# Recommendation tower: ids spread over the partitions by TensorE, eleven tables selected and fifteen gathered

## The chip, the cores and the metric

One core of one Trainium2 chip. The metric is the device time of one execution in microseconds (us), the median of three runs.

## The reference

512 samples; 26 embedding tables of 1,000 to 125,000 rows by 128 columns; per sample one row is taken from each, all pairwise dot products of the 26 rows and one dense row are formed, and a network of three layers follows. All is float32.

```python
e = jnp.stack([tbl_0[ids[:, 0]], ..., tbl_25[ids[:, 25]]], axis=1)      # 512 x 26 x 128
T = jnp.concatenate([r_dense[:, None, :], e], axis=1)                   # 512 x 27 x 128
z = jnp.einsum('bnd,bmd->bnm', T, T)[:, iu0, iu1]                       # 351 pairs, n < m
h = jnp.concatenate([z, r_dense], axis=1)                               # 512 x 479
h = jnp.maximum(h @ W_top1 + b_top1, 0.0)                               # 512
h = jnp.maximum(h @ W_top2 + b_top2, 0.0)                               # 256
y = h @ W_top3                                                          # 512 x 1
```

## The kernel before

Twelve small tables (at most 1250 rows) are selected: each is loaded whole as 8 or 10 chunks of 125 rows, VectorE compares the 512 ids, which a DMA has written to all partitions, with the row numbers, and TensorE multiplies the table's chunk, split by ScalarE and VectorE in a high and a low part, with that one-hot matrix. The 14 other tables are gathered by GpSimd with one indirect DMA for each table and each tile of 128 samples, 56 in all; TensorE transposes what lands in groups of up to four tables ("rows"), four groups a tile, sixteen in all. ScalarE copies both kinds to featT. Then come, tile by tile, the products of pairs (four batches a tile, P0 to P3), their packing by VectorE and ScalarE, a transpose (pairsT), and for each two tiles the layers; the dense part of layer 1 is a step of its own. All engines walk through one list, the schedule, which interleaves these steps, so that a row group whose gathers haven't landed holds TensorE at its place in the list.

Of the kernel before, what the change touches and what calls it, by code (L numbers as in the profile page):

```python
# [6 lines left out]
P = 128  # L7
B = 512
# [8 lines left out]


SELECT_PARTS = 125
SELECTED_COUNT = 12  # L20
SELECTED = sorted((f for f in range(TABLES) if ROWS[f] <= 1250), key=lambda f: ROWS[f])[:SELECTED_COUNT]
GATHERED = [f for f in range(TABLES) if f not in SELECTED]
PLACES = [ROWS[f] // SELECT_PARTS for f in SELECTED]
# [2 lines left out]
ROW0_AT = {n: at for at, n in enumerate(sorted(set(PLACES)))}  # L26
GROUP = 4
GROUPS = -(-len(GATHERED) // GROUP)
GATHERS_IN_SELECTION = 50


SLOTS = 32
# [40 lines left out]
DENSE_CHUNK = PAIR_CHUNKS  # L73
CHUNKS1 = PAIR_CHUNKS + 1

WARM_UP_PRODUCTS = 11
ONEHOTS = 12
IDS_BUFFERS = 3
PART_BUFFERS = 3
AHEAD = 2  # L80

# [39 lines left out]
def schedule():  # L121

    order = [("keep_warm", WARM_UP_PRODUCTS)]
    for k in range(SELECTED_COUNT):
        if k == 1:
            order.append(("dense_high", 0))  # L130
        order += [("select", k), ("rows", 1 if k >= ROWS_BEHIND else 0)]

    P0, P1, P2, P3 = ([("products", BATCHES * t + n) for n in range(BATCHES)] for t in range(TILES))
    row = ("rows", 1)
    order += [
        ("weights_in", 0), ("dense_low", 0),
        P0[0], ("select_late", 0), row, ("weights_in", 1),
        P0[1], ("select_late", 1), row,
        P0[2], P0[3], ("pack", 0), P1[0], row,
        P1[1], ("pack_act", 0), ("weights_in", 2), row, ("pairsT", 0),  # L140
        P1[2], ("dense", 0), row,
        P1[3], ("pack", 1),
        P2[0], ("pack_act", 1), ("pairsT", 1),
        P2[1], ("layer1", 0),
        P2[2], P2[3], ("pack", 2),
        P3[0], ("pack_act", 2), P3[1], ("pairsT", 2),
        P3[2], P3[3], ("pack", 3), ("pack_act", 3), ("layer2", 0), ("dense", 1),
        ("pairsT", 3), ("scores", 0), ("layer1", 1), ("keep_warm", 3), ("layer2", 1), ("keep_warm", 2), ("scores", 1),
    ]
    group = 0  # L150
    for step, n in order:
        if step == "rows":
            for group in range(group, group + n):
                yield step, group
            group += n > 0
        else:
            yield step, n
# [6 lines left out]
def build(nc, idx, ids_by_table, dense_t, tables, w1, w2, b2, w3, out):  # L164
    fp32, fp32r, i32 = mybir.dt.float32, mybir.dt.float32r, mybir.dt.int32
    ALU, ACT = mybir.AluOpType, mybir.ActivationFunctionType

    with ExitStack() as ctx:
        def sb(name, shape, dt=fp32):
            return ctx.enter_context(nc.sbuf_tensor(name, shape, dt))  # L170

        def sem(name):
            return ctx.enter_context(nc.semaphore(name))

        idx_sb = sb("idx_sb", [P, TILES, TABLES], i32)
        ids_all = sb("ids_all", [P, IDS_BUFFERS, B], i32)
        ids_rel = sb("ids_rel", [P, IDS_BUFFERS, B])
        minus_row0 = sb("minus_row0", [P, len(ROW0_AT)])
        partition = sb("partition", [P, 1])
        identity = sb("identity", [P, P])  # L180
# [8 lines left out]
        dense_h = sb("dense_h", [P, B], fp32r)  # L189
        dense_l = sb("dense_l", [P, B], fp32r)  # L190
        products = sb("products", [P, 2, MOVING, SLOTS])
        narrow = sb("narrow", [P, NARROW, SLOTS])
        packed = sb("packed", [P, 2, PACKED])
        pairs_h = sb("pairs_h", [P, PAIR_CHUNKS, SAMPLES], fp32r)
# [17 lines left out]
        gram = ctx.enter_context(nc.psum_tensor("gram", [P, GRAM_BANKS, 512], fp32))  # L212

        idx_landed = sem("idx_landed")
        ids_landed = [sem(f"ids_landed{k}") for k in range(IDS_BUFFERS)]
        first_places_landed = sem("first_places_landed")
        raw_landed = [sem(f"raw_landed{k}") for k in range(RAW_BUFFERS)]
        dense_landed = sem("dense_landed")
# [3 lines left out]
        identity_ready = sem("identity_ready")  # L222
        partition_ready = sem("partition_ready")
        row0_ready = sem("row0_ready")
        ids_rel_done = sem("ids_rel_done")
# [81 lines left out]

        @block.sync
        def _(sp):
            for n in range(LOADS):  # L310
                buf = n % RAW_BUFFERS
                if n < SELECTED_COUNT:
                    if n >= IDS_BUFFERS:
                        sp.wait_ge(ids_rel_done, n - IDS_BUFFERS + 1)
                    sp.dma_start(ids_all[:, n % IDS_BUFFERS, :], ids_by_table[n:n + 1, :].broadcast_to([P, B])
                                 ).then_inc(ids_landed[n % IDS_BUFFERS], 16)
                if n == 0:
                    for dst, src in table_parts(0, end=DIRECT):
                        sp.dma_start(dst, src).then_inc(first_places_landed, 16)
                    continue  # L320
                if n >= RAW_BUFFERS:
                    sp.wait_ge(load_low, n - RAW_BUFFERS + 1)
                if n == RAW_BUFFERS:
                    sp.wait_ge(chunk_selected, DIRECT)
                if n < SELECTED_COUNT:
                    for dst, src in table_parts(n):
                        sp.dma_start(dst, src).then_inc(raw_landed[buf], 16)
                elif n < SELECTED_COUNT + 2:
                    half = W1_HALVES[n - SELECTED_COUNT]
                    sp.dma_start(raw[:, buf, 0:WEIGHT_COLS], w1[:, WEIGHT_COLS * half:WEIGHT_COLS * (half + 1)]  # L330
                                 ).then_inc(raw_landed[buf], 16)
                else:
                    sp.dma_start(raw[:, buf, 0:N1 * HIDDEN2], w2).then_inc(raw_landed[buf], 16)
                if n == 1:
                    sp.dma_start(denseT[:], dense_t).then_inc(dense_landed, 16)
            for at, x in enumerate((b2, w3)):
                sp.dma_start(b2_w3[:, at, :], x.rearrange("o (c p) -> p (o c)", p=P), allow_slow_non_contiguous=True
                             ).then_inc(b2_w3_landed, 16)
            out_by_pair = out.rearrange("(t b) o -> t o b", b=SAMPLES)
            for n in range(PAIRS):  # L340
                sp.wait_ge(y_done, n + 1)
                sp.dma_start(out_by_pair[n], y_row[:, SAMPLES * n:SAMPLES * (n + 1)]).then_inc(stored[n], 16)
            for n in range(PAIRS):
                sp.wait_ge(stored[n], 16)
# [43 lines left out]
        def _(act):  # L388
# [8 lines left out]

            def ids_in(k):
                buf, at = k % IDS_BUFFERS, ROW0_AT[PLACES[k]]
                act.wait_ge(ids_landed[buf], 16 * (k // IDS_BUFFERS + 1))  # L400
                if k >= IDS_BUFFERS:
                    act.wait_ge(onehot_built, CHUNK0[k - IDS_BUFFERS + 1])
                nc.scalar.activation(ids_rel[0:SELECT_PARTS, buf, :], ids_all[0:SELECT_PARTS, buf, :], ACT.Identity,  # L403
                                     bias=minus_row0[0:SELECT_PARTS, at:at + 1]).then_inc(ids_rel_done, 1)

            act.dma_start(idx_sb[:], idx.rearrange("p (t f) -> p t f", t=TILES)).then_inc(idx_landed, 16)
# [68 lines left out]
        def _(dve):  # L475
# [10 lines left out]
            def build_onehots(k, places):  # L486
                for c in places:
                    n = CHUNK0[k] + c
                    if n >= ONEHOTS:
# [5 lines left out]
            nc.vector.memset(packed[:, :, BIAS_AT:], 0.0).then_inc(packed_set, 1)  # L495
            dve.wait_ge(packed_set, 1)
            nc.vector.memset(packed[:, :, BIAS_AT:BIAS_AT + 1], 1.0).then_inc(packed_set, 1)
            nc.vector.memset(featT[:].rearrange("p t g b s -> p (t g b) s")[:, :, FEATURES:SLOTS], 0.0
                             ).then_inc(padding_set, 1)
            for step, n in SCHEDULE:  # L500
                if step == "select":
                    dve.wait_ge(ids_rel_done, n + 1)
# [58 lines left out]
        def _(pe):  # L561
# [5 lines left out]
            for step, n in SCHEDULE:  # L567
                if step == "keep_warm":
# [7 lines left out]
                    warm = rowsT[:, 0, :] if groups_turned == 0 else gram[:, 0, 0:P]  # L576
                    for _ in range(n):
                        nc.tensor.matmul(warm, identity[:], identity[:], start=True, stop=True)  # L578
                elif step == "select":
                    if n >= 1:  # L580
                        pe.wait_ge(load_low, n + 1)
# [2 lines left out]
                    for c in range(PLACES[n]):  # L584
# [8 lines left out]
                        if m < DIRECT:  # L593
                            nc.tensor.matmul(dst, raw[0:SELECT_PARTS, 0, D * c:D * (c + 1)], hot.bitcast(fp32),
                                             start=(c == 0), stop=False).then_inc(chunk_selected, 1)
                        else:
                            nc.tensor.matmul(dst, table_h[0:SELECT_PARTS, n % PART_BUFFERS, c, :], hot,  # L597
                                             start=(c == 0), stop=False)
                            nc.tensor.matmul(dst, table_l[0:SELECT_PARTS, n % PART_BUFFERS, c, :], hot,  # L599
                                             start=False, stop=(c == PLACES[n] - 1)).then_inc(chunk_selected, 1)  # L600
                elif step == "select_late":
                    if n == 0:
                        pe.wait_ge(selected_copied, SELECTED_COUNT - 1)
                    for c in late_places(n):
                        hot = onehot[0:SELECT_PARTS, (CHUNK0[-2] + c) % ONEHOTS, EARLY:B]
                        dst = sums[:, SELECTED_COUNT % 2, EARLY:B]
                        for part in (table_h, table_l):
                            last = nc.tensor.matmul(
                                dst, part[0:SELECT_PARTS, (SELECTED_COUNT - 1) % PART_BUFFERS, c, :], hot,
                                start=(c == 0 and part is table_h), stop=(c == PLACES[-1] - 1 and part is table_l))  # L610
# [12 lines left out]
                elif step == "products":  # L623
                    t, batch = divmod(n, BATCHES)
                    if n == 0:
                        pe.wait_ge(selected_copied, SELECTED_COUNT)
                        pe.wait_ge(dense_copied, 1)
                        pe.wait_ge(padding_set, 1)
                    if n == BATCHES * EARLY // P:
                        pe.wait_ge(late_copied, 1)  # L630
                    if batch == 0:
# [13 lines left out]
                elif step == "dense":  # L645
# [8 lines left out]
                    for u in range(N1):  # L654
                        w_h, w_l = (x[:, DENSE_CHUNK, P * u:P * (u + 1)] for x in (w1_h, w1_l))
                        for part, (left, right) in enumerate(((w_h, d_h), (w_l, d_h), (w_h, d_l))):
                            nc.tensor.matmul(layer1_block(u), left, right, start=(part == 0 and u % BLOCKS == 0),  # L657
                                             stop=False)
# [13 lines left out]
                elif step == "layer1":  # L672
# [3 lines left out]
                    for g in range(BANKS1):  # L676
                        blocks = range(BLOCKS * g, BLOCKS * (g + 1))
                        for u in blocks:
                            for c in range(PAIR_CHUNKS):
                                for w in (w1_h, w1_l):  # L680
                                    nc.tensor.matmul(layer1_block(u), w[:, c, P * u:P * (u + 1)], pairs_h[:, c, :],  # L681
                                                     start=False, stop=False)
                        pe.wait_ge(pairs_low, PAIR_TILES * (n + 1))
                        for u in blocks:
                            for c in range(PAIR_CHUNKS):
                                last = nc.tensor.matmul(layer1_block(u), w1_h[:, c, P * u:P * (u + 1)], pairs_l[:, c, :],  # L686
                                                        start=False,
                                                        stop=(u == blocks[-1] and c == PAIR_CHUNKS - 1))
                        last.then_inc(h1_summed, 1)
                elif step == "layer2":  # L690
# [6 lines left out]
                    for g in range(BANKS1):  # L697
                        units = range(BLOCKS * g, BLOCKS * (g + 1))
                        pe.wait_ge(h1_high, BANKS1 * n + g + 1)
                        for u in units:  # L700
                            for o in range(N2):
                                for w in (w2_h, w2_l):
                                    nc.tensor.matmul(hidden2(o), w[:, u, P * o:P * (o + 1)], h1T_h[:, u, :],  # L703
                                                     start=(u == 0 and w is w2_h), stop=False)
# [59 lines left out]
```

## Time and profile before

| | before |
|---|---|
| median of 3 runs (lowest to highest) | 128.72 us (127.56 to 129.69) |
| profiled execution's own time | 128.72 us |
| its span in the profile | 126.9 us |
| TensorE matmul busy | 107.9 us, 85% |
| VectorE / ScalarE / GpSimd busy | 85.2 / 71.4 / 66.0 us |
| DMA | 15.79 MB |
| mean granted TensorE clock | 0.973 of full speed |

The span is the stretch from the first to the last instruction of the profiled execution; the time is measured outside of it, and is 1.8 us longer here. A matmul line that says x105 counts merged instructions; matmuls overlap, so the step from one start to the next is shorter than the duration of one.

### The profile page before, as it was taken

How to read it: one execution, taken by the hardware profiler on the slowest of the kernel's cores; microseconds unless marked ns; L12 is line 12 of the kernel's file. 1: busy time of each engine (PE TensorE's matmuls, PEld its weight loads, DVE VectorE, ACT ScalarE, POOL GpSimd, SP SyncE). 2: the span in 40 equal slices, each digit the busy share in tenths (PEclk: the TensorE clock that was granted, in tenths of full speed). 3: DMA queues.
4: the chain of work that ended last, by engine and by line, in shares of the span. 5: the costliest groups of instructions: out<-in, count | busy, mean ns of one | idle time of the engine just before them, and what ended most of it. 6: DMA issues, size and time to landing. Idle time of an engine off the chain costs nothing. (4 is left out here: it accounts for less than half of the span.)

```text
span 126.9 us, 2665 instructions
## 1 busy us (share of the span) xinstructions
PE 107.9 (85%) x1000; PEld 90.5 (71%) x1000; DVE 85.2 (67%) x209; ACT 71.4 (56%) x133; POOL 66.0 (52%) x63
## 2 busy tenths in 40 slices
PE   4979679969969696999999979629967996999993
PEld 4935468848848484888888959408956995997990
DVE  5287599997899969699970675742258259961221
ACT  2445599868768383845637848564265157532311
POOL 2388778888888888788887877773000000000000
PEclk9999999999999999999999999985599999999999
DMA  3999999999999999626531112221000000000000
GB/s 64 282 292 282 277 270 266 263 242 242 239 236 246 255 235 197 220 53 203 170 76 44 47 41 62 54 54 41 0 5 3 0 5 0 5 0 0 5 0 0
DMA packets 6802, 15.79 MB, mean 124 GB/s; under 512 B 2219, under 2 KB 2346, under 8 KB 6790
## 3 DMA queue, kind: packets, MB, share of 16 engines
q1 hardware_dynamic: 4700, 11.58, 36.1%
q0 software_dynamic: 1792, 3.67, 11.4%
q10 hardware_dynamic: 298, 0.37, 1.1%
q8 instruction: 8, 0.13, 0.4%
q14 instruction: 4, 0.03, 0.1%
HBM read 15.62 MB, written 0.00 MB: 123 GB/s over the span
## 5 line engine op out<-in xcount | busy, mean ns | idle before, releaser
L366 POOL DMA_INDIRECT rows<-tbl,idx_sb x56 | 65.2, 1164 | 20.0 <-issue 8.8
L597 PE MATMUL sums<-onehot,table_h 125*128 125x512 f32 (+1 forms) x105 | 41.0, 394 | 2.1 <-DVE onehot L491 2.1
L491 DVE TENSOR_SCALAR onehot<-ids_rel 125x512 fp32r<-125x512 f32 x108 | 39.1, 429 | 2.4 <-ACT ids_rel L403 2.2
L599 PE MATMUL sums<-onehot,table_l 125*128 125x512 f32 (+1 forms) x105 | 39.6, 381 | 0.0
L597 PEld LDWEIGHTS sums<-onehot,table_h 125*128 125x128 f32 x105 | 19.7, 188 | 6.5 <-DVE onehot L491 2.3
L599 PEld LDWEIGHTS sums<-onehot,table_l 125*128 125x128 f32 x105 | 19.8, 188 | 3.6 <-issue 0.2
L440 ACT COPY featT<-rowsT 128x512 f32<-128x512 f32 (+1 forms) x16 | 16.1, 1004 | 10.6 <-PE rowsT L620 10.6
L424 ACT COPY featT<-sums 128x512 f32<-128x512 f32 (+1 forms) x12 | 12.5, 1041 | 13.5 <-PE sums L599 13.5
L483 DVE TENSOR_TENSOR table_l<-raw,table_h 125x1280 fp32r<-125x1280 f32 (+2 forms) x12 | 15.8, 1319 | 6.2 <-ACT table_h L396 3.8
L620 PE MATMUL rowsT<-identity,rows 128*128 128x128 f32 x56 | 12.0, 293 | 9.0 <-DMA rows<-tbl,idx_sb 7.0
L641 PE MATMUL gram<-featT 128*64 128x52 f32 x512 | 17.6, 228 | 0.2 <-ACT featT L424 0.2
L641 PEld LDWEIGHTS gram<-featT 128*64 128x64 f32 x512 | 16.4, 143 | 1.9 <-issue 1.1
L620 PEld LDWEIGHTS rowsT<-identity,rows 128*128 128x128 f32 x56 | 7.4, 143 | 13.2 <-DMA rows<-tbl,idx_sb 11.7
L378 DVE COPY products<-gram 32x208 f32<-32x208 f32 x32 | 12.0, 376 | 7.1 <-PE gram L641 6.6
L396 ACT CAST table_h<-raw 125x1280 fp32r<-125x1280 f32 (+2 forms) x12 | 13.5, 1127 | 4.0 <-DMA raw<-tbl 4.0
L378 ACT COPY products<-gram 32x208 f32<-32x208 f32 x32 | 10.3, 322 | 5.2 <-PE gram L641 5.0
L403 ACT ACTIVATE ids_rel<-ids_all,minus_row 125x512 f32<-125x512 int32 x12 | 8.6, 717 | 2.2 <-DMA ids_all<-ids_by_table 2.2
L549 DVE SCALAR_TENSOR_TENSOR onehot<-sums,onehot 128x512 fp32r<-128x512 f32 x4 | 2.8, 692 | 7.9 <-ACT onehot L462 7.9
L578 PE MATMUL rowsT<-identity 128*128 128x128 f32 x22 | 5.0, 426 | 1.6 <-POOL identity L352 1.6
L462 ACT ACTIVATE onehot<-sums 128x512 fp32r<-128x512 f32 x4 | 2.4, 598 | 6.8 <-PE sums L686 6.8
L681 PE MATMUL sums<-pairs_h,w_h 128*128 128x256 f32 x24 | 6.1, 292 | 0.0
L578 PEld LDWEIGHTS rowsT<-identity 128*128 128x128 f32 x22 | 4.8, 331 | 1.6 <-POOL identity L352 1.6
(62 smaller groups left out, 108.5 us busy)
## 6 DMA issues: line engine op xcount, KB each, us to landing
raw<-tbl SPq DMA_DIRECT2D x6, 560.0 KB
ids_all<-ids_by_table SPq DMA_DIRECT2D x12, 256.0 KB, 9.0
raw<-tbl SPq DMA_DIRECT2D x5, 448.0 KB
raw<-w SPq DMA_DIRECT2D x3, 512.0 KB
rows<-tbl,idx_sb POOLq DMA_INDIRECT x56, 6.5
raw<-tbl SPq DMA_DIRECT2D x6, 65.0 KB
raw<-tbl ACTq DMA_DIRECT2D x1, 280.0 KB
raw<-tbl SPq DMA_DIRECT2D x5, 52.0 KB
```

Of the source, the lines that this page charges most:

```text
L366: pool.indirect_dma_start(rows[:, t % 2, s, :], None, tables[f], bass.IndirectOffsetOnAxis(ap=idx_sb[:, t, f:f + 1], axis=0)).then_inc(row ...
L378: last = copy(products[rows_of_b, t % 2, :, BATCH * batch:BATCH * (batch + 1)], src)
L396: nc.scalar.copy(high, raw[0:parts, n % RAW_BUFFERS, first:cols]).then_inc(load_high, 1)
L424: nc.scalar.copy(slot_view(SELECT_SLOT0 + n, samples), by_sample(sums[:, n % 2, samples])).then_inc(selected_copied, 1)
L440: nc.scalar.copy(dst.rearrange("p g b f -> p f b g"), rowsT[:, 0:len(slots), :].rearrange("p f (b g) -> p f b g", b=FOUR)).then_inc(rows_c ...
L483: nc.vector.tensor_tensor(low, raw[0:parts, n % RAW_BUFFERS, first:cols], high.bitcast(fp32), ALU.subtract).then_inc(load_low, 1)
L491: nc.vector.tensor_scalar(onehot[0:SELECT_PARTS, n % ONEHOTS, :], ids_rel[0:SELECT_PARTS, k % IDS_BUFFERS, :], float(c), None, ALU.is_equa ...
L578: nc.tensor.matmul(warm, identity[:], identity[:], start=True, stop=True)
L597: nc.tensor.matmul(dst, table_h[0:SELECT_PARTS, n % PART_BUFFERS, c, :], hot, start=(c == 0), stop=False)
L599: nc.tensor.matmul(dst, table_l[0:SELECT_PARTS, n % PART_BUFFERS, c, :], hot, start=False, stop=(c == PLACES[n] - 1)).then_inc(chunk_selec ...
L620: last = nc.tensor.transpose(rowsT[:, i, :], rows[:, t % 2, s, :], identity[:])
L641: last = nc.tensor.matmul(dst.rearrange("p (b j) -> p b j", b=TWO), two.rearrange("p b s -> p (b s)"), two[:, :, 1:FEATURES], start=True, ...
```

## The change

The ids of the selected tables are no longer written to all partitions by DMA, one load of 256 KB a table. One load brings them to 11 partitions, VectorE casts them, and for each table TensorE multiplies a one-row selector (a column of the identity, repeated) with them, which leaves the ids of that table on all partitions in a bank of PSUM that the products use later; ScalarE reads them there. The first four are made in the warm-up, whose products go from 11 to 9, the others three tables ahead. Eleven tables are selected in place of twelve, so fifteen are gathered: 60 gathers, still four groups a tile (the last now of three tables). Ten row groups lie within the selection (before eleven), six behind it (before five); these six are put later in the list, between later steps. The load of the dense input and its copy come later.

```diff
-SELECTED_COUNT = 12
+SELECTED_COUNT = 11
...
-GATHERS_IN_SELECTION = 50
+GATHERS_IN_SELECTION = 54
...
-WARM_UP_PRODUCTS = 11
+WARM_UP_PRODUCTS = 5, 4
...
+SPREAD_BANKS = 4
...
-    order = [("keep_warm", WARM_UP_PRODUCTS)]
+    order = [("keep_warm", WARM_UP_PRODUCTS[0])] + [("spread_ids", k) for k in range(SPREAD_BANKS)]
+    order.append(("keep_warm", WARM_UP_PRODUCTS[1]))
     for k in range(SELECTED_COUNT):
-        if k == 1:
+        if k == 4:
             order.append(("dense_high", 0))
+        if SPREAD_BANKS <= k + 3 < SELECTED_COUNT:
+            order.append(("spread_ids", k + 3))
         order += [("select", k), ("rows", 1 if k >= ROWS_BEHIND else 0)]
...
         P0[0], ("select_late", 0), row, ("weights_in", 1),
         P0[1], ("select_late", 1), row,
-        P0[2], P0[3], ("pack", 0), P1[0], row,
+        P0[2], P0[3], ("pack", 0), P1[0],
         P1[1], ("pack_act", 0), ("weights_in", 2), row, ("pairsT", 0),
-        P1[2], ("dense", 0), row,
-        P1[3], ("pack", 1),
+        P1[2], ("dense", 0),
+        P1[3], ("pack", 1), row,
         P2[0], ("pack_act", 1), ("pairsT", 1),
-        P2[1], ("layer1", 0),
-        P2[2], P2[3], ("pack", 2),
+        P2[1], ("layer1", 0), row,
+        P2[2], P2[3], ("pack", 2), row,
         P3[0], ("pack_act", 2), P3[1], ("pairsT", 2),
...
# SyncE
+            sp.dma_start(ids_rows[:], ids_by_table).then_inc(ids_rows_landed, 16)
...
-                if n < SELECTED_COUNT:
-                    if n >= IDS_BUFFERS:
-                        sp.wait_ge(ids_rel_done, n - IDS_BUFFERS + 1)
-                    sp.dma_start(ids_all[:, n % IDS_BUFFERS, :], ids_by_table[n:n + 1, :].broadcast_to([P, B])
-                                 ).then_inc(ids_landed[n % IDS_BUFFERS], 16)
...
-                if n == 1:
+                if n == 3:
                     sp.dma_start(denseT[:], dense_t).then_inc(dense_landed, 16)
# ScalarE, ids_in
-                act.wait_ge(ids_landed[buf], 16 * (k // IDS_BUFFERS + 1))
+                act.wait_ge(ids_spread, k + 1)
+                ids = gram[0:SELECT_PARTS, k % SPREAD_BANKS, :]
...
-                nc.scalar.activation(ids_rel[0:SELECT_PARTS, buf, :], ids_all[0:SELECT_PARTS, buf, :], ACT.Identity,
+                nc.scalar.activation(ids_rel[0:SELECT_PARTS, buf, :], ids, ACT.Identity,
# VectorE, ahead of its list
+            dve.wait_ge(identity_ready, 1)
+            nc.vector.tensor_copy(ones_at[:], identity[0:SELECTED_COUNT, 0:SELECTED_COUNT]).then_inc(ones_ready, 1)
...
+            dve.wait_ge(ids_rows_landed, 16)
+            nc.vector.tensor_copy(ids_rows_r[:], ids_rows[:]).then_inc(ids_rows_ready, 1)
# TensorE
+                elif step == "spread_ids":
+                    if n == 0:
+                        pe.wait_ge(ones_ready, 1)
+                        pe.wait_ge(ids_rows_ready, 1)
+                    if n >= SPREAD_BANKS:
+                        pe.wait_ge(ids_rel_done, n - SPREAD_BANKS + 1)
+                    nc.tensor.matmul(gram[:, n % SPREAD_BANKS, :], ones_at[:, n:n + 1].broadcast_to([SELECTED_COUNT, P]),
+                                     ids_rows_r[:], start=True, stop=True).then_inc(ids_spread, 1)
...
# TensorE, first products
+                        pe.wait_ge(ids_rel_done, SELECTED_COUNT)
```

## Rows read from the trace of the kernel before

**Rows 1.** The page's costliest groups: instructions | busy, mean ns | idle before, releaser.

```profile
L366 POOL DMA_INDIRECT rows<-tbl,idx_sb x56 | 65.2, 1164 | 20.0 <-issue 8.8
L620 PE MATMUL rowsT<-identity,rows 128*128 128x128 f32 x56 | 12.0, 293 | 9.0 <-DMA rows<-tbl,idx_sb 7.0
```

**Rows 2.** Timeline: start, duration (us), instructions; end of selection, last gather.

```profile
63.77 0.39 PE L599 MATMUL sums<-onehot,table_l 125*128 125x512 f32 x1
64.00 0.39 PE L597 MATMUL sums<-onehot,table_h 125*128 125x512 f32 x1
...
68.07 0.29 PE L599 MATMUL sums<-onehot,table_l 125*128 125x256 f32 x1
...
85.78 1.05 POOL L366 DMA_INDIRECT rows<-tbl,idx_sb  x1 [0.30 <-issue]
```

**Rows 3.** Timeline of TensorE behind the last gather, then one window's busy times, clock.

```profile
102.04 3.94 PE L641 MATMUL gram<-featT 128*64 128x52 f32 x128
...
82.00:90.00 8.00, 5.37 (x52) 4.25 (x49) 3.28 (x6) 4.62 (x15) 3.88 (x4) 0.68 0.15 41
```

More of the change, by code:

```diff
@@ L175, in build @@
         idx_sb = sb("idx_sb", [P, TILES, TABLES], i32)
-        ids_all = sb("ids_all", [P, IDS_BUFFERS, B], i32)
         ids_rel = sb("ids_rel", [P, IDS_BUFFERS, B])
@@ L191, in build @@
         products = sb("products", [P, 2, MOVING, SLOTS])
+        ids_rows = sb("ids_rows", [SELECTED_COUNT, B], i32)
+        ids_rows_r = sb("ids_rows_r", [SELECTED_COUNT, B], fp32r)
+        ones_at = sb("ones_at", [SELECTED_COUNT, SELECTED_COUNT], fp32r)
         narrow = sb("narrow", [P, NARROW, SLOTS])
@@ L214, in build @@
         idx_landed = sem("idx_landed")
-        ids_landed = [sem(f"ids_landed{k}") for k in range(IDS_BUFFERS)]
+        ids_rows_landed = sem("ids_rows_landed")
+        ids_rows_ready = sem("ids_rows_ready")
+        ones_ready = sem("ones_ready")
+        ids_spread = sem("ids_spread")
         first_places_landed = sem("first_places_landed")
```

## The prediction

> Up to 87 us the kernel is bound by the gathers. GpSimd issues 56 of them back to back, 1.16 us each and 0.3 us between them [rows 1], the last at 85.8 us [rows 2], and the row groups, which sit early in the list, hold TensorE for them: 9.0 us idle ahead of the row transposes [rows 1], and around the last of them the granted clock is only 0.68 [rows 3]. Behind the last gather TensorE still has P2, P3 and both layers to do, about 38 us.
>
> What the change takes away: one selected table, 20 products at a step of 0.23 us, about 4.6 us of TensorE [rows 2], and the 12 loads of 256 KB for the ids, 3.1 of 15.8 MB, which compete with the gathers' landings. It adds 11 short products (2.5 us, partly in place of warm-up) and four gathers, up to 4 x 1.46 = 5.9 us on GpSimd [rows 1]. What it moves matters most: the last row group now stands ahead of P3 alone, with P2 and the first layer 1 ahead of it. So the later gathers are covered by work that used to stand behind them.
>
> The sum: the selection ends near 62 us in place of 68. The last gather is issued at 87 to 91 us and lands some 2.5 us later. TensorE, with a few short waits left, reaches the last row group at 92 to 95 us. The first products of P3, inside the batch run that began at 102.0, stood near 104 us [rows 3]; they come near 96. The 23 us behind them stay: a span near 119, and with the 1.8 us between span and time, 121 us.
>
> The strongest way to the other side: TensorE stays tied to GpSimd through to the last group, the four gathers shift all 38 us behind them, and nothing is covered: 128.7 + 5.9 = 134.6 us. It needs the moved groups to give nothing, which the order of the list makes unlikely. A clock that falls again in the waits would cost 2 to 3 us, not the sign.
>
> I predict 121.0 us, range 117.0 to 125.0; faster by over 2%: 0.93, within 2%: 0.05, slower by over 2%: 0.02.

## The result and the profile after

The changed kernel takes 120.61 us (median of 12 runs, 118.95 to 123.24), the kernel before 128.69 us (12 runs, 127.16 to 129.69). The ratio is 0.937, with a 95% interval of 0.931 to 0.942. The profiled execution took 119.24 us, with a span of 117.4 us and a mean granted clock of 1.0. Some executions of a kernel take a few per cent longer than its others, and the ratios leave these out: of the changed kernel seven count (118.95 to 120.62 us, median 120.09), of the kernel below with early row groups one (129.24 us) and of the one with ids by DMA two (121.34 and 121.64 us), too few for an interval.

The lines of the page after that answer to [rows 1], of the same two groups (instructions | busy, mean ns | idle before, releaser), with its clock line and the gathers' DMA line (the last number is the median from issue to landing; before it was 6.5 us):

```profile
PEclk9999999999999999999999999999999999999999
...
L373 POOL DMA_INDIRECT rows<-tbl,idx_sb x60 | 67.6, 1126 | 19.5 <-issue 8.8
L640 PE MATMUL rowsT<-identity,rows 128*128 128x128 f32 x60 | 10.2, 279 | 3.2 <-DMA rows<-tbl,idx_sb 3.2
...
rows<-tbl,idx_sb POOLq DMA_INDIRECT x60, 3.0
```

GpSimd issues as closely as before, four times more. TensorE's idle time ahead of the row transposes is 3.2 us in place of 9.0 (the waits for gathers in it 3.2 in place of 7.0), and the clock doesn't fall. The timeline of TensorE after (start, duration), which answers to [rows 2] and [rows 3]: the end of the selection, the waits, the last two row groups and the first products of P3 (x32 is one batch, so x64 is two).

```profile
62.20 0.28 PE L619 MATMUL sums<-onehot,table_l 125*128 125x256 f32 x1
...
66.65 0.33 PE L640 MATMUL rowsT<-identity,rows 128*128 128x128 f32 x1 [0.62 <-DMA rows<-tbl,idx_sb]
...
70.36 0.33 PE L640 MATMUL rowsT<-identity,rows 128*128 128x128 f32 x1 [0.81 <-DMA rows<-tbl,idx_sb]
71.08 0.33 PE L640 MATMUL rowsT<-identity,rows 128*128 128x128 f32 x1 [0.39 <-DMA rows<-tbl,idx_sb]
...
77.12 0.33 PE L640 MATMUL rowsT<-identity,rows 128*128 128x128 f32 x1 [1.37 <-DMA rows<-tbl,idx_sb]
...
90.73 0.60 PE L640 MATMUL rowsT<-identity,rows 128*128 128x128 f32 x4
91.26 2.08 PE L662 MATMUL gram<-featT 128*64 128x52 f32 x64
93.26 0.55 PE L640 MATMUL rowsT<-identity,rows 128*128 128x128 f32 x3
94.92 2.08 PE L662 MATMUL gram<-featT 128*64 128x52 f32 x64 [1.11 <-ACT featT L448]
```

The last gather, from GpSimd's timeline, and the window that answers to the last of [rows 3]:

```profile
87.67 0.94 POOL L373 DMA_INDIRECT rows<-tbl,idx_sb  x1 [0.30 <-issue]
...
82.00:90.00 8.00, 6.39 (x99) 6.01 (x98) 4.81 (x17) 4.37 (x15) 5.09 (x6) 1.00 0.20 53
```

The last gather is issued 1.9 us later than before (87.67, before 85.78). The last two row groups, at 90.73 and 93.26 us, wait for no gather at all. In 82 to 90 us TensorE was busy for 5.37 us at a clock of 0.68; now it is for 6.39 us at the full one.

For comparison, the same stretch of the kernel before: its clock line, TensorE's waits for gathers (total, times, longest), the end of its last such wait, its last row group, and the window of 86 to 92 us.

```profile
PEclk9999999999999999999999999985599999999999
PE rowsT L620 <- DMA rows<-tbl,idx_sb: 7.0, 9, 1.3
...
85.83 0.47 PE L620 MATMUL rowsT<-identity,rows 128*128 128x128 f32 x1 [0.98 <-DMA rows<-tbl,idx_sb]
...
91.49 0.52 PE L620 MATMUL rowsT<-identity,rows 128*128 128x128 f32 x2
91.94 2.08 PE L641 MATMUL gram<-featT 128*64 128x52 f32 x64
...
86.00:92.00 6.00, 6.00 (x52) 5.35 (x53) 1.31 (x4) 1.98 (x4) 0.82 (x1) 0.52 0.07 22
```

The last wait for a gather ended at 85.83 us, with 41.1 us of work behind it (of 126.9). The last row group, at 91.49 us, waited for none: the products ahead of it took longer than its gathers needed to land. Of the 7.0 us of waits for gathers 4.6 lie behind the end of the selection (68.36 us).

### The profile page after: what moved, and what is told of

It reads as the page before. It is cut to its first block, busy times and chain, and to the rows that moved or that the text cites. A ratio compares the mean times of both kernels' runs of the same rounds, so it can differ in the third digit from the quotient of the medians.

```text
span 117.4 us, 2625 instructions
## 1 busy us (share of the span) xinstructions
PE 106.2 (90%) x991; PEld 87.2 (74%) x991; DVE 80.2 (68%) x200; ACT 68.1 (58%) x130; POOL 68.3 (58%) x67
## 4 chain that ended last, share of the span: by engine, by line
PE 77%; issue 7%; DMA 5%; DVE 4%; POOL 2%; ACT 1%; POOLq 1%; DVEq 0%
PE sums L617 18%; PE sums L619 17%; PE gram L662 9%; PE sums L702 5%; DMA rows<-tbl,idx_sb 5%; PE gram L597 4%; PE rowsT L640 4%; PE sums L614 4%; PE sums L678 3%; PE sums L707 2%; POOL rows L373 2%; DVE featT L508 2%; PE rowsT L724 2%; PE rowsT L590 2%; PE mlpT L724 2%
## 5 line engine op out<-in xcount | busy, mean ns | idle before, releaser
L373 POOL DMA_INDIRECT rows<-tbl,idx_sb x60 | 67.6, 1126 | 19.5 <-issue 8.8
L617 PE MATMUL sums<-onehot,table_h 125*128 125x512 f32 (+1 forms) x95 | 37.1, 394 | 0.0
L499 DVE TENSOR_SCALAR onehot<-ids_rel 125x512 fp32r<-125x512 f32 x98 | 35.1, 428 | 1.7 <-ACT ids_rel L411 1.7
L619 PE MATMUL sums<-onehot,table_l 125*128 125x512 f32 (+1 forms) x95 | 35.7, 380 | 0.0
L432 ACT COPY featT<-sums 128x512 f32<-128x512 f32 (+1 forms) x11 | 11.4, 1038 | 18.5 <-PE sums L619 18.5
L619 PEld LDWEIGHTS sums<-onehot,table_l 125*128 125x128 f32 x95 | 17.9, 189 | 3.3 <-issue 0.2
L491 DVE TENSOR_TENSOR table_l<-raw,table_h 125x1024 fp32r<-125x1024 f32 (+2 forms) x11 | 14.3, 1304 | 5.8 <-ACT table_h L403 5.8
L403 ACT CAST table_h<-raw 125x1024 fp32r<-125x1024 f32 (+2 forms) x11 | 12.3, 1114 | 1.2 <-DMA raw<-tbl 1.2
L411 ACT ACTIVATE ids_rel<-gram,minus_row 125x512 f32<-125x512 f32 x11 | 7.5, 682 | 1.8 <-PE gram L597 1.8
L491 DVE TENSOR_TENSOR w_l<-raw,w_h 128x1024 fp32r<-128x1024 f32 x2 | 2.5, 1226 | 6.1 <-ACT w_h L403 6.1
L597 PE MATMUL gram<-ids_rows_r,ones_at 11*128 11x512 f32 x11 | 5.5, 554 | 0.7 <-DVE ids_rows_r L511 0.7
```

What stands on the lines that cost most here:

```text
L373: pool.indirect_dma_start(rows[:, t % 2, s, :], None, tables[f], bass.IndirectOffsetOnAxis(ap=idx_sb[:, t, f:f + 1], axis=0)).then_inc(row ...
L403: nc.scalar.copy(high, raw[0:parts, n % RAW_BUFFERS, first:cols]).then_inc(load_high, 1)
L432: nc.scalar.copy(slot_view(SELECT_SLOT0 + n, samples), by_sample(sums[:, n % 2, samples])).then_inc(selected_copied, 1)
L491: nc.vector.tensor_tensor(low, raw[0:parts, n % RAW_BUFFERS, first:cols], high.bitcast(fp32), ALU.subtract).then_inc(load_low, 1)
L499: nc.vector.tensor_scalar(onehot[0:SELECT_PARTS, n % ONEHOTS, :], ids_rel[0:SELECT_PARTS, k % IDS_BUFFERS, :], float(c), None, ALU.is_equa ...
```

## The experiments

The change has three separable parts: which tables are selected, how the ids get to the partitions, and where the row groups stand. The first four runs shared the runs of the kernel before (128.61 us), the last two had their own (129.26 us).

| kernel | tables selected | ids by | row groups | median us (lowest to highest) | ratio, 95% interval |
|---|---|---|---|---|---|
| before | 12 | DMA | early | 128.61 (127.63 to 129.96) | 1 |
| late row groups alone | 12 | DMA | late | 120.58 (120.17 to 122.86) | 0.940 (0.929 to 0.950) |
| twelve tables | 12 | TensorE | late | 120.34 (120.22 to 122.75) | 0.937 (0.926 to 0.948) |
| ids by DMA | 11 | DMA | late | 122.69 (121.34 to 124.03) | none; medians 0.954 |
| row groups early again | 11 | TensorE | early | 132.41 (129.24 to 134.72) | none; medians 1.030 |
| after | 11 | TensorE | late | 120.61 (118.95 to 123.24) | 0.937 (0.931 to 0.942), own runs |

### Late row groups alone

```diff
--- before
-        P0[0], ("select_late", 0), row, ("weights_in", 1),
+        P0[0], ("select_late", 0), ("weights_in", 1),
...
-        P0[2], P0[3], ("pack", 0), P1[0], row,
+        P0[2], P0[3], ("pack", 0), P1[0],
...
-        P1[2], ("dense", 0), row,
-        P1[3], ("pack", 1),
+        P1[2], ("dense", 0),
+        P1[3], ("pack", 1), row,
...
-        P2[1], ("layer1", 0),
-        P2[2], P2[3], ("pack", 2),
+        P2[1], ("layer1", 0), row,
+        P2[2], P2[3], ("pack", 2), row,
```

> The kernel before with its last five row groups moved to the later places in the list; twelve tables and the id loads by DMA stay. Theory 1, the later row groups are the main cause: they take away the waits for gathers and the stretch at the low clock behind the selection, which ends near 68.3 us as before; TensorE then needs some 28 us to the first products of P3 and 22.5 us behind them, 119.5 us of span and about 121.5 us of time, most of the whole gain. Theory 2, the earlier end of the selection (68.4 to 62.2 us, by the table cut and the ids off the DMA) is the main cause: the order alone gives the rest, 3.5 us, about 125 us of time.

Measured: 120.58 us, 8.0 us less than before and the same as the whole change. Its span is 118.4 us. TensorE's timeline: end of the selection, one row group between, the last one, and P3.

```profile
66.74 0.28 PE L599 MATMUL sums<-onehot,table_l 125*128 125x256 f32 x1
...
82.62 0.66 PE L620 MATMUL rowsT<-identity,rows 128*128 128x128 f32 x4
...
94.44 0.44 PE L620 MATMUL rowsT<-identity,rows 128*128 128x128 f32 x2
95.88 2.08 PE L641 MATMUL gram<-featT 128*64 128x52 f32 x64 [1.01 <-ACT featT L440]
```

Theory 1 holds: the selection ends only 1.3 us earlier than before, and from there to the first products of P3 it takes 28.9 us (95.88 - 67.02). Before it took 35.7 us (104.0 - 68.36, where P3 starts halfway in the run of four batches at 102.04). Behind the selection no row group waits for a gather any more (4.6 us before), and its clock stays full. Its DMA traffic is that of before (15.79 MB), and its gathers even land later (median 7.7 us), so neither the table cut nor the spreading is needed for the gain, nor the later load of the dense input, which this kernel hasn't either. In the profiled execution GpSimd issued its last gather at 83.21 us, 2.6 us earlier than before. This isn't where the gain comes from: the kernel with twelve tables below issues its last one at 85.56 us, as before, and is as fast.

### Row groups early again

```diff
--- after
-        P0[2], P0[3], ("pack", 0), P1[0],
+        P0[2], P0[3], ("pack", 0), P1[0], row,
...
-        P1[2], ("dense", 0),
-        P1[3], ("pack", 1), row,
+        P1[2], ("dense", 0), row, row,
+        P1[3], ("pack", 1),
...
-        P2[1], ("layer1", 0), row,
-        P2[2], P2[3], ("pack", 2), row,
+        P2[1], ("layer1", 0),
+        P2[2], P2[3], ("pack", 2),
```

> The changed kernel with its six row groups behind the selection back at the early places, the sixth right behind the fifth; eleven tables and the ids by TensorE stay. Theory 1: TensorE reaches the last group with nothing but P0 and half of P1 done, stands still for gathers that are issued until 88.6 us, and has some 35 us left behind them: span near 125 us, time near 127 us, and a fall of the granted clock is likely. Theory 2: the early end of the selection is kept, so most of the gain too: 123 to 124 us of time.

Measured: 132.41 us by the median. Its four executions took 129.24, 132.39, 132.43 and 134.72 us; the kernel before took 127.63 to 129.96 us. So all of the gain is gone, and the time is beyond both theories even by the fastest execution; that the kernel is slower than before isn't shown, as 129.24 us lies in the range of before. The profiled execution is the one of 132.43 us. Its clock line, the end of its selection, its last gather and the last row group:

```profile
PEclk9999999999999999999999999559555899999999
```

```profile
61.08 0.28 PE L619 MATMUL sums<-onehot,table_l 125*128 125x256 f32 x1
...
92.28 0.47 PE L640 MATMUL rowsT<-identity,rows 128*128 128x128 f32 x1 [0.97 <-DMA rows<-tbl,idx_sb]
92.68 3.66 PE L662 MATMUL gram<-featT 128*64 128x52 f32 x64
```

```profile
89.75 0.94 POOL L373 DMA_INDIRECT rows<-tbl,idx_sb  x1 [0.30 <-issue]
```

The selection ends at 61 us, 7 us earlier than before, and none of it is left: the row groups hold TensorE until the last gather has landed at 92.3 us, and 38 us stand behind that (before 35 us, from 91.5 to 126.9). Theory 2 falls with this run, and theory 1 has the path right and the time too low. The clock is the likeliest reason: its mean is 0.61 over 82 to 98 us in this execution, with 11.4 us of TensorE's work in there. No run shows how much it cost.

### Twelve tables

```diff
--- after
-SELECTED_COUNT = 11
+SELECTED_COUNT = 12
-GATHERS_IN_SELECTION = 54
+GATHERS_IN_SELECTION = 50
...
-        P0[0], ("select_late", 0), row, ("weights_in", 1),
+        P0[0], ("select_late", 0), ("weights_in", 1),
```

> The changed kernel with twelve tables selected and fourteen gathered; ids by TensorE and late row groups stay. Theory 1: the twelfth table's 20 products (4.6 us) push the end of the selection to about 67 us, but the waits for gathers behind it (about 4 us in the changed kernel) go away in exchange, so that 0 to 2 us are lost: 120.6 to 122.5 us of time. Theory 2: all of it is lost, 125 us.

Measured: 120.34 us, the same as with eleven. Theory 1 holds, and its lowest forecast (120.6 us) was still 0.3 us too high. The profiled execution had a spell at the low clock near 90 us and took 122.69 us, so that its late part isn't compared. Up to there its timeline shows the exchange: the selection ends at 68.1 us, 5.7 us later than with eleven, but in TensorE's list of waits there is no wait of a row transpose for a gather at all, against 3.2 us after. With the full clock throughout, its executions took 120.22, 120.25 and 120.34 us and those of the changed kernel 118.95, 119.24 and 119.70 us. At the same clock the table cut may thus be worth 1.0 us. The medians hide this, as most executions of the changed kernel had a lower mean clock.

### Ids by DMA

The kernel after, with the id loads and ScalarE's reads of before and without the spreading products (warm-up 11 in one piece). Of its edit only the main lines are shown.

```diff
--- after
+                if n < SELECTED_COUNT:
+                    if n >= IDS_BUFFERS:
+                        sp.wait_ge(ids_rel_done, n - IDS_BUFFERS + 1)
+                    sp.dma_start(ids_all[:, n % IDS_BUFFERS, :], ids_by_table[n:n + 1, :].broadcast_to([P, B])
+                                 ).then_inc(ids_landed[n % IDS_BUFFERS], 16)
...
-                act.wait_ge(ids_spread, k + 1)
-                ids = gram[0:SELECT_PARTS, k % SPREAD_BANKS, :]
+                act.wait_ge(ids_landed[buf], 16 * (k // IDS_BUFFERS + 1))
+                ids = ids_all[0:SELECT_PARTS, buf, :]
```

> The changed kernel with the ids written to all partitions by DMA again, one load of 256 KB a table, and without the spreading products; eleven tables and late row groups stay. Theory 1: the gathers land late again within the selection (median near 6 us in place of 3.0) and its row groups wait for them, which moves the end of the selection by 1 to 2 us, of which the waits behind it take some back: 121 to 122 us of time. Theory 2: the DMA load is what held the selection up, it ends 3 us or more later: 123.5 us or more.

Measured: 122.69 us, 2.1 us more than the changed kernel by the medians of all executions. The two of which the ratio could be formed took 121.34 and 121.64 us, 1.4 us more than the changed kernel's 120.09 us and within theory 1 (121 to 122). TensorE's waits, in total, times and longest, and the gathers' DMA line:

```profile
PE rowsT L624 <- DMA rows<-tbl,idx_sb: 6.0, 7, 1.5
PE sums L601 <- DVE onehot L495: 2.8, 4, 1.4
```

```profile
rows<-tbl,idx_sb POOLq DMA_INDIRECT x60, 6.0
```

The gathers land at 6.0 us in place of 3.0, the row groups wait 6.0 us in place of 3.2, and the selection ends at 64.4 us in place of 62.5. Theory 1 also has the selection's end right (1.9 us later), and theory 2 falls. With fifteen tables gathered the spreading is worth between 1 and 2 us, from two executions; with fourteen (late row groups alone against twelve tables, 120.58 and 120.34 us) nothing that can be measured.

### Filled waits

The kernel before with work put in the waits of its last four row groups, to part the waits from the low clock.

```diff
--- before
+                        if n >= 12:
+                            for _ in range(4):
+                                nc.tensor.matmul(rowsT[:, i, :], identity[:], identity[:], start=True, stop=True)
                         pe.wait_ge(rows_landed[s], 16 * (t + 1))
```

> The kernel before with four idle products of the identity ahead of each gathered table's wait in the last four row groups, so that TensorE works on in those waits; nothing is moved and nothing more is computed. It parts the two things that the later row groups may have taken away. If the waits alone cost the time (theory 1a), the granted clock stays at 1.0 and the time stays within 1 us of 128.6. If the low clock behind them is the larger part (theory 1b), as the dense products suggest in part (2.7 us at the low clock, 1.6 us in the changed kernel), the time falls by 4 us or more. My estimate lies between: 2 to 2.5 us are the clock, so about 126.5 us, with the gathers' last at 85 to 86 us as before.

Measured: 133.37 us (132.52 to 134.29), ratio 1.035 (1.023 to 1.047): all three forecasts missed. The waits for gathers shrank to 1.0 us, but each group of four tables now took 4.1 us. Half of one such group in TensorE's timeline (x8 are the records of four idle products, two each), and below it the windows of a later stretch (busy us of TensorE, its loads, VectorE, ScalarE and GpSimd, then the granted clock):

```profile
85.64 1.16 PE L621 MATMUL rowsT<-identity 128*128 128x128 f32 x8
86.63 0.27 PE L623 MATMUL rowsT<-identity,rows 128*128 128x128 f32 x1
86.74 1.06 PE L621 MATMUL rowsT<-identity 128*128 128x128 f32 x8
87.64 0.27 PE L623 MATMUL rowsT<-identity,rows 128*128 128x128 f32 x1
```

```profile
99.00:102.00 3.00, 3.00 (x40) 2.73 (x41) 1.90 (x5) 1.12 (x3) 0.00 (x0) 0.66 0.01 3
102.00:104.00 2.00, 2.00 (x14) 2.00 (x14) 0.00 (x0) 0.00 (x0) 0.00 (x0) 0.66 0.00 0
104.00:106.00 2.00, 2.00 (x19) 2.00 (x18) 0.69 (x1) 0.60 (x1) 0.00 (x0) 1.00 0.00 0
```

The clock, full at 82 to 90 us here, fell at 99 to 104 us instead. So the run doesn't part the two terms. It shows that idle products of this length bring nothing: four of them take 0.9 us ahead of each gathered table, also where there was less to wait for, so the products behind the last group started at 94.87 us in place of 91.94, and the clock fell later.

### Row groups later still

```diff
--- after
-        P0[0], ("select_late", 0), row, ("weights_in", 1),
+        P0[0], ("select_late", 0), ("weights_in", 1),
...
-        P0[2], P0[3], ("pack", 0), P1[0],
-        P1[1], ("pack_act", 0), ("weights_in", 2), row, ("pairsT", 0),
-        P1[2], ("dense", 0),
-        P1[3], ("pack", 1), row,
+        P0[2], P0[3], ("pack", 0), P1[0], row,
+        P1[1], ("pack_act", 0), ("weights_in", 2), ("pairsT", 0),
+        P1[2], ("dense", 0), row,
+        P1[3], ("pack", 1),
...
-        P2[1], ("layer1", 0), row,
+        P2[1], row, ("layer1", 0), row,
```

> The changed kernel with four of its six late row groups later by one to three steps. Theory A: the table cut gave nothing, although it ends the selection 4.5 us earlier than the late row groups alone do, because TensorE then comes too early to the row groups and waits 3.2 us for gathers; with the groups later these waits go and 2 to 3 us come back, down to a bound set by the last gather (landed at 90 us, then 1.1 us of copy and 22.5 us): 117.5 to 118.6 us of time. Theory B: the tail is bound by something else (copies and packing on VectorE and ScalarE), and the time stays at 120.6 us.

Measured: 119.91 us (119.11 to 120.07), ratio 0.928 (0.919 to 0.937), between the theories; its interval overlaps that of the changed kernel, so that a gain isn't shown. TensorE's waits:

```profile
PE mlpT L690 <- issue: 2.3, 2, 1.6
PE mlpT L690 <- DVE packed L391: 2.0, 1, 2.0
...
PE rowsT L640 <- DMA rows<-tbl,idx_sb: 1.5, 3, 0.9
```

The waits for gathers fell from 3.2 to 1.5 us, but those ahead of the transposes of the packed pairs (mlpT) grew from 2.3 to 4.3 us (for 2.3 of these the profile names no releaser), and a spell at the low clock followed (0.65 in 84 to 88 us). So the waits that ate the table cut's gain can be moved but came back as another one. Theory A fits in that these waits shrink with later groups; that the time comes back with them it had wrong.

## Why the prediction was right

The time, 120.61 us, is 0.4 us from the forecast 121.0, and the main cause is the one that it named.

**The main cause is the place of the last row groups in the list.** The kernel before with this reordering alone, twelve tables and the ids by DMA, took 120.58 us, against 128.61 us before: all of the gain. The changed kernel with its row groups back at the early places took 129.24 us at best and 132.41 us by the median: none of it. Before, the last of the early row groups stood ahead of P1[3]. Between the end of the selection at 68.4 us and there, TensorE waited 4.6 us for gathers, the last of these waits ended at 85.83 us, and P1[3], P2, P3 and the layers had 35 us to go from 91.5 us. Now layer 1 and the first half of P2 are worked on before GpSimd's last gathers are needed, and the last group, at 93.26 us, waits for none. The work from the first products of P3 to the end is as long as before (22.5 us from 94.92, before 22.9 from 104.0); what got shorter is the way to them. With the reordering alone it takes 28.9 us from the end of the selection to P3, in place of 35.7. In the changed kernel the waits for gathers fell from 7.0 to 3.2 us over the whole execution, and the granted clock in 82 to 90 us rose from 0.68 to 1.00.

**Step by step.** The end of the selection was put near 62 us (62.5), the last gather's issue at 87 to 91 (87.7), the last row group at 92 to 95 (93.3), the start of P3 near 96 (94.9), the span near 119 (117.4 in an execution with the full clock throughout, 118.2 to 118.7 in four at 0.986).

**Where it read or sized the steps wrongly.** It called the kernel before bound by the gathers up to 87 us, with all of 9.0 us of idle time due to them. Of these, 7.0 us were waits for gathers and 2.0 for VectorE's one-hot matrices, and the two last gathers held nobody: the last wait ended at 85.83 us and the last row group, at 91.49 us, waited for nothing. It priced the 11 spreading products at 0.23 us each (2.5 us in all); within the selection each took 0.43 us.

**The table cut was sized wrongly, and the close number is in part luck.** The prediction listed the 4.6 us of the twelfth table, with the ids' loads, as what the change takes away, and let the selection's end run 6 us ahead into the sum. From its end of the selection at 62 us to its start of P3 at 96 us lie 34 us, where before there were 35.7. So in the sum most of the gain comes from the earlier end of the selection, though the words put the moved groups first; the run with these alone has it the other way round, 1.3 us by the end of the selection and 6.8 us behind it. The selection of the changed kernel did end 5.9 us earlier (62.5 and 68.4 us), but by the medians the kernel got nothing for it: with twelve tables kept and all else changed it took 120.34 us, the same. The trace shows where most of it went. Against the kernel with the reordering alone, whose selection ends at 67.0 us, the changed one comes 4.5 us earlier to the end of the selection but only 1.0 us earlier to P3 (94.9 and 95.9 us). Of the 3.5 us given back the largest part are 3.2 us of waits for gathers, where the reordered kernel has none behind its selection: four gathers more are due, and TensorE comes to them earlier. The 1.0 us stays in the spans (117.4 and 118.4 us) and in the times at full clock (118.95 to 119.70 us with eleven tables, 120.22 to 120.34 us with twelve), and is smaller than what the clock does from one execution to the next. With some groups put later still, the waits for gathers fell to 1.5 us and those ahead of the packed pairs' transposes grew by 2.0 us: 119.91 us. The table cut and the spreading without the reordering brought nothing (129.24 us at best, against 127.63 to 129.96 us before).

**The loads of the ids did compete with the gathers.** With the loads of 256 KB a table put back in place of the spreading products, the gathers of the changed kernel landed 6.0 us after their issue, without them 3.0 us (medians), and TensorE waited 6.0 us for them in place of 3.2. The Trainium skill says on the page "DMA: Bandwidth & Descriptors", section "Queues, rings and completion order", that each DMA engine takes turns between the queues that have work for it, packet by packet. By that rule a gather shares the engines with every load in flight, and these landings agree. It is worth 1 to 2 us with eleven tables (the faster two of the four executions with the loads took 121.34 and 121.64 us, the fastest seven of the changed kernel's twelve 118.95 to 120.62 us), and nothing measurable with twelve (120.58 and 120.34 us), where in neither kernel a row group behind the selection waits for a gather.

**The way to the other side was real as a loss of the gain, and not by its price.** It said that with TensorE tied to GpSimd to the last group, four gathers more would shift all behind them by 5.9 us and give 134.6 us. The changed kernel with the early places took 129.24 to 134.72 us. In its profiled execution GpSimd issued the last gather 4.0 us later than before (89.75 and 85.78 us), but the products behind the last row group began only 0.7 us later (92.68 and 91.94 us), as that group had not waited before; the other 2.9 us of its longer span (130.5 and 126.9 us) came behind that: its clock was 0.50 in 92 to 100 us, that of the kernel before was full there. The condition, that the moved groups give nothing, wasn't met.

**The clock's share** has no term in the sum: the prediction saw the low clock of before (0.68 in 82 to 90 us) and named only a new fall as a risk of 2 to 3 us. Before, the dense products took 2.7 us from 88.76 to 91.49 us, and take 1.6 us now (78.78 to 80.39). How much of the 8 us are waits and how much is clock stays open: TensorE's waits for gathers between the selection and P3 fell by 4.6 us with the reordering alone, and the slower products of 86 to 92 us, at a clock of 0.52 there, are worth up to 2.9 us (an estimate, 0.48 x 6). Filling the waits of the kernel before with idle products was meant to part them, and made the row groups themselves longer: 133.4 us, against 129.3 us of the kernel before beside it.

## What to carry to other kernels

Where one engine's issue rate sets when data comes, look at how much work stands behind the last arrival in the consumer's list, and move work that doesn't need it ahead of the wait; here this alone gave 6%. Work saved ahead of such a wait gives little by itself, as the engine only comes to it earlier: of 4.5 us here 1.0 was left. Idle work in a wait isn't free: it has to be shorter than the wait in every case.

## What the runs showed of the hardware that was not expected

One kernel's executions differ with the granted clock, and by more than the 1.0 us that the table cut may be worth. The changed kernel took 118.95, 119.24 and 119.70 us with a mean clock of 1.0, 120.09 to 122.97 us at 0.986, and 122.33 to 123.24 us at 0.972. The mean clock doesn't tell all of it, as the 2.9 us between the executions at 0.986 show. The reordering alone took 120.17 to 120.72 us at 1.0, and 122.86 us at 0.986. Of the two levels, 1.2 and 2.4 GHz, the lower one is half the full clock, as the 0.50 in 86 to 88 us of the kernel before shows. A spell at the lower level can lie in a stretch in which TensorE is busy without a gap, as at 99 to 104 us with idle products in the waits (0.66, busy 5.0 of 5.0 us); before that fall stood a stretch with 2.0 us of waiting in 4 (95 to 99 us). The Trainium skill, "TensorE: Matmul & The Clock Gate", "Part 1: The HAM clock gate", says: "the default state is throttled, and activity releases the throttle." The traces here agree as far as they go: each of three falls (near 85 us before, 99 us with idle products in the waits, 84 us with the groups later still) came in or right behind a stretch with waits. Not each wait brings a fall: the changed kernel's profiled execution waited 1.4, 1.6 and 1.1 us between 75 and 95 us and kept the full clock.

A spreading product, of 11 partitions by 512 columns, is no cheaper for TensorE than one of the selection with 125 partitions. Within the selection it takes 0.43 us from its start to the next product, and that one 0.34 us, against 0.23 us for the steps further on:

```profile
24.79 0.49 PE L597 MATMUL gram<-ids_rows_r,ones_at 11*128 11x512 f32 x1
25.22 0.50 PE L617 MATMUL sums<-onehot,table_h 125*128 125x512 f32 x1
25.56 0.40 PE L619 MATMUL sums<-onehot,table_l 125*128 125x512 f32 x1
25.79 0.39 PE L617 MATMUL sums<-onehot,table_h 125*128 125x512 f32 x1
```
